# Small attention of two layers in one phase each, on transposed scores with 32-row head tiles

**Profiler page.** How to read it: one execution, slowest core, us unless ns; L and a number is a source line. 1 busy time by engine, 2 the same in 40 slices (tenths; PEclk the granted TensorE clock), 3 DMA queues, 4 the chain that set the end, 5 groups by cost and what they waited for, 6 DMA issues and landing times. The chain is left out here.

```text
span 1278.7 us, 20377 instructions
## 1 busy us (share of the span) xinstructions
PE 1099.1 (86%) x7638; PEld 895.2 (70%) x7638; DVE 752.4 (59%) x1879; ACT 566.6 (44%) x1013; POOL 246.0 (19%) x269
## 2 busy tenths in 40 slices
PE   6968889779889789999799999774688979889898
PEld 3536777658758668888677777564676858768786
DVE  2356778766466465555566666476536747553644
ACT  3426777627437344444233333312336636434343
POOL 1210000032041033344200000151104022032442
PEclk9967999989999889999899999875799989979999
DMA  9400000000000022333000000100100000022232
GB/s 351 144 2 1 2 2 2 1 1 1 1 1 2 15 87 87 92 97 101 16 1 2 2 2 2 40 1 0 34 1 1 2 1 1 1 87 87 87 103 75
DMA packets 17841, 49.02 MB, mean 38 GB/s; under 512 B 3088, under 2 KB 5264, under 8 KB 17616
## 3 DMA queue, kind: packets, MB, share of 16 engines
q1 hardware_dynamic: 17744, 47.72, 11.6%
HBM read 46.53 MB, written 1.05 MB: 37 GB/s over the span
## 5 line engine op out<-in xcount | busy, mean ns | idle before, releaser
L1119 POOL TENSOR_TENSOR p_WML<-p_raw,p_WMH 128x768 fp32r<-128x768 f32 x62 | 114.3, 1845 | 197.2 <-ACT p_WMH L1221 191.5
L1279 ACT ACTIVATE p_AHI<-p_A 128x512 fp32r<-128x512 f32 x62 | 39.2, 632 | 172.3 <-DVE p_A L1438 172.3
L202 POOL TENSOR_SCALAR rstds<-mvs 128x4 f32<-128x4 f32 x16 | 4.2, 260 | 560.7 <-DVE mvs L197 560.7
L892 PE MATMUL PS<-p_V,p_PTS 128*128 128x128 f32 x768 | 95.6, 275 | 0.0
L1438 DVE TENSOR_TENSOR p_A<-p_A,PS 128x512 f32<-128x512 f32 x62 | 42.6, 688 | 89.0 <-PE PS L1175 88.6
L892 PEld LDWEIGHTS PS<-p_V,p_PTS 128*128 128x128 f32 x768 | 91.0, 193 | 0.0
L954 ACT ACTIVATE p_E<-p_E 128x768 f32<-128x768 f32 x64 | 54.1, 846 | 70.9 <-DVE p_E L1020 70.9
L818 POOL TENSOR_SCALAR p_KMH<-p_QKH,CP 128x256 fp32r<-128x256 f32 x128 | 63.4, 514 | 97.1 <-PE PS L875 52.5
L583 PE MATMUL PS<-p_FT,p_PTS 128*128 128x128 f32 x512 | 67.5, 287 | 16.1 <-DVE XNS L732 14.3
L583 PEld LDWEIGHTS PS<-p_FT,p_PTS 128*128 128x128 f32 x512 | 63.2, 200 | 22.2 <-DVE p_PTS L768 20.9
L1012 DVE TENSOR_REDUCE p_mx<-PS 128x2 f32<-128x512 f32 x64 | 44.2, 691 | 57.0 <-PE PS L875 57.0
(11 more groups left out here) (442 smaller groups left out, 3213.0 us busy)
## 6 DMA issues: line engine op xcount, KB each, us to landing
p_raw<-in_moe SPq DMA_DIRECT2D x62, 448.0 KB, 3.2
p_fr<-in_fold SPq DMA_DIRECT2D x16, 512.0 KB, 3.9
p_raw<-in_wpack SPq DMA_DIRECT2D x8, 416.0 KB, 7.7
CP<-in_consts SPq DMA_DIRECT2D x1, 1726.0 KB, 12.5
XS<-in_x SPq DMA_DIRECT2D x1, 1024.0 KB, 15.2
W2R<-in_ffn SPq DMA_DIRECT2D x4, 256.0 KB, 4.7
p_W3R<-in_ffn SPq DMA_DIRECT2D x4, 256.0 KB, 3.5
out<-XS SPq DMA_DIRECT2D x8, 128.0 KB, 2.5
```

Of the source, the lines that this page charges most:

```text
L892: m = pe.matmul(PS[:, 6 + n % 2, at:at + P], PTS[:, n % 2, hh, c * P:c * P + P], V[:, 2 * j + kt].rearrange("p h d -> p (h d)")[:, lo:lo + ...
L1119: g.tensor_tensor(WML[:, n % RING, :], raw[:, n % RAW, 0:SEL], WMH[:, n % RING, 0:SEL].bitcast(F32), ALU.subtract).then_inc(s["w_lo"], 1)
```

**Starting point.**

| | us |
|---|---|
| median of 3 runs | 1288.71 (1272.35 to 1290.92) |
| the profiled execution | 1280.48 |
| its span, first to last instruction | 1278.7 |
| PE busy in the span | 1099.1 (86%) |
| DVE busy | 752.4 (59%) |
| ACT busy | 566.6 (44%) |
| POOL busy | 246.0 (19%) |

**Reference program.**

```python
# layer 0 (its norm is a layernorm followed by an RMS norm with weight w_ln1)
h = _rms(x, w_ln1)
q, k, v = (h @ wq + bq), (h @ wk + bk), (h @ wv + bv)     # 16 heads of 16
q, k = _rope(q, k)
scores = jnp.einsum('bqhd,bkhd->bhqk', q, k) * HEAD_DIM ** (-0.5)
scores = jnp.where(causal, scores, finfo.min)
attn = jax.nn.softmax(scores, axis=-1)
x = x + jnp.einsum('bhqk,bkhd->bqhd', attn, v).reshape(B, S, 256) @ wo
# layer 3: the same without rope, bias and RMS norm; k and v come from a context of
# 64 features; the result is added to x with a gate
```

**Patch.**

`small_attention(layer)` is now one phase for all four batches, and there are two such phases instead of four.

- Queries are kept twice for each unit of 8 heads (one batch, half of the heads), once with the even and once with the odd heads' rows zeroed (`par`), so a tile of 32 rows holds one head of a pair; keys are not masked. Only the buffers of four units exist; the projections of later units are done in the loop, each at a step of the table `LOOP`.
- The loop runs over 32 pairs. In step n PE starts the turned scores of pair n with the negated maxima (`turned_first`), and then alternates: two turned matmuls of pair n (row tiles of one parity of `n`), two score matmuls of pair n + 3 (the other two row tiles). After the 24 matmuls come four mask matmuls. The maxima are turned once in two pairs, the values (`values`, with 32-column tiles, V and ones) once in two pairs, the output once in a unit.
- Scores have one buffer (two banks), turned scores have one buffer (two banks), so scores wait for the maxima of the pair before (`mxd`) and turned scores for the exponential of the pair before (`ex`).
- ACT takes the exponential out of PSUM in four buffers `E`. In each step its queue holds the exponential, then on odd steps the copy of the turned maxima, then high parts, then on every fourth step the high part of the context.
- DVE's queue holds in each step the reductions of pair n + 3, the maxima, low parts, bias and rope, and once in a unit the reciprocal and the division of the context.
- In layer 0 the layernorm and the RMS norm are one factor (`stats_rms_gpsimd`, made in the stage before); the residual's plain layernorm is made in the loop.

```diff
+        def small_attention(layer):
+            NU, NP, NQ = 2 * B, 8 * B, 4 * B
+            AHEAD = 3
...
+                SC, ST, ND, OUT, AUX, MT = 0, 2, 4, 5, 6, 7
+                LOOP = [("q", 2, 0), ("k", 2, 1), ("q", 3, 2), ("k", 3, 3), ("v", 1, 4), ("t", 2, 5), ("t", 3, 6), ("q", 4, 8), ("k", 4, 10),
+                        ("q", 5, 12), ("v", 2, 13), ("k", 5, 14), ("q", 6, 16), ("k", 6, 18), ("q", 7, 20), ("v", 3, 21), ("k", 7, 22)]
...
+                        def scores(n, qt, n3, hh):
+                            u, p, rr = split_of(n)
+                            r = 2 * rr + hh
+                            rows = slice(32 * r, 32 * r + 32)
+                            left, right = ((QH, KH), (QH, KL), (QL, KH))[n3]
+                            lo, nk = (P, S) if qt else (0, P)
+                            pe.matmul(PS[:, SC + hh, lo:lo + nk], left[rows, u % 4, p, qt * P:qt * P + P], right[rows, u % 4, 0:nk],
+                                      start=n3 == 0 and qt == 1, stop=False, skip_group_check=True)
...
+                        def turned(n, kt, n3, hh):
...
+                            pe.matmul(PS[:, ST + hh, lo:hi], left[rows, u % 4, kt * P:kt * P + P], right[rows, u % 4, p, kt * P:S],
+                                      start=False, stop=False, skip_group_check=True)
...
+                        def values(q):
+                            for kt in range(2):
+                                lo, hi = (S, S + P) if kt else (0, S)
+                                for part in range(2):
+                                    for r in range(4):
+                                        left = OZ[:, 16 * p:16 * p + 32] if part else VZ[:, 2 * j + kt, 4 * o + r, 16 * p:16 * p + 32]
+                                        m = pe.matmul(PS[32 * r:32 * r + 32, ND, part * S + kt * P:part * S + S], left, E[:, (2 * q + r // 2) % 4, r % 2, lo:hi],
...
+                        for n in range(NP):
+                            m = n + AHEAD
+                            turned_first(n)
+                            if m < NP:
+                                scores_wait(m)
+                            for b in range(2):
+                                for n3 in range(3):
+                                    for hh in range(2):
+                                        turned(n, b, n3, hh)
+                                    if m < NP:
+                                        for hh in range(2):
+                                            scores(m, 1 - b, n3, hh)
+                            if m < NP:
+                                scores_mask(m)
+                            turned_mask(n)
+                            if n % 2 and (n + 1) // 2 < NQ:
+                                maxima((n + 1) // 2)
+                            for c, i in due(n):
+                                item(c, i)
+                            if n % 2 == 0 and n >= 2:
+                                values(n // 2 - 1)
+                            if n % 4 == 3 and n >= 7:
+                                output((n - 7) // 4)
...
-        for h in range(HALVES):
-            small_attention(0, h)
+        small_attention(0)
...
-        for h in range(HALVES):
-            small_attention(3, h)
+        small_attention(3)
```

More of the change, by code:

```diff
@@ new lines, in small_attention @@
+                if own:
+                    FIRST = [("t", 0, 4), ("t", 1, 5), ("q", 0, 6), ("k", 0, 7), ("q", 1, 4), ("k", 1, 5), ("v", 0, 2)]
+                else:
+                    FIRST = [("k", 0, 7), ("k", 1, 6), ("v", 0, 2), ("t", 0, 4), ("t", 1, 5), ("q", 0, 3), ("q", 1, 1)]
+                ITEMS = [(c, i) for c, i, _ in FIRST + LOOP]
+                BANK = [b for _, _, b in FIRST] + [AUX] * len(LOOP)
+                AT = {item: k for k, item in enumerate(ITEMS)}
+                QK = [item for item in ITEMS if item[0] in "qk"]
@@ new lines, in small_attention, with due, free_after, highs @@
+                QKAT = {item: k for k, item in enumerate(QK)}
+                def due(n):
+                    return [(c, i) for c, i, step in LOOP if step == n]
+                def free_after(k):
+                    return max([j + 1 for j in range(k) if BANK[j] == BANK[k]], default=0)
+                def highs(k):
+                    return sum(2 if c == "q" else 1 for c, _ in QK[:k])
+                def split_of(n):
+                    u, r = divmod(n, 4)
+                    return u, r // 2, r % 2
@@ new lines, in _ @@
+                        warm(pe, WARM["norm"], bank=0)
+                        if own:
+                            item("t", 0)
+                            item("t", 1)
+                            warm(pe, WARM["split"], bank=0)
+                        for c, i, _ in FIRST[2 if own else 0:]:
+                            if not own and (c, i) == ("q", 0):
+                                warm(pe, WARM["split"], bank=0)
+                            item(c, i)
+                        for n in range(AHEAD):
+                            scores_wait(n)
+                            if n == 0 and not own:
+                                pe.wait_ge(s["aux_v"], AT["q", 1] + 1)
+                            for qt in (1, 0):
+                                for n3 in range(3):
+                                    for hh in range(2):
+                                        scores(n, qt, n3, hh)
+                            scores_mask(n)
@@ new lines, in _ @@
+                        for c, i, _ in FIRST:
+                            high(c, i)
+                        maxima(0)
+                        for n in range(NP):
+                            exps(n)
+                            if n % 2 and (n + 1) // 2 < NQ:
+                                maxima((n + 1) // 2)
+                            for c, i in due(n):
+                                high(c, i)
+                            if n % 4 == 1 and n >= 5:
+                                context_hi((n - 5) // 4)
+                            if own and n % 8 == 5 and n >= 13:
+                                squares((n - 13) // 8)
@@ L1063, in experts @@
+                        context(NU - 1)
+                        context_lo(NU - 1)
+                        residual(B - 1)
         def experts(layer):
```

589 lines of the change are left out of this document (345 added, 244 removed).

**Effect.** The edit saved 5.1% of the run time.

| | before | after |
|---|---|---|
| median of 4 runs, us | 1289.72 (1272.35 to 1290.92) | 1223.51 (1212.04 to 1234.8) |
| span of the profiled execution | 1278.7 | 1210.3 |
| layer 0's stage (both halves before) | 184.3 | 148.6 |
| layer 3's stage (both halves before) | 161.6 | 137.2 |
| setup, which the change leaves alone | 83.4 | 74.9 |

The ratio is 0.9487, with a 95% interval of 0.9424 to 0.9549; 1226 us were predicted. The two stages give 35.6 + 24.4 = 60.0 of the 68.4 us between the two spans, and the setup gives 8.5. All other stages stand within 1 us of each other. Split as in the prediction, the loops grew from 211 to 222 us and everything else in the stages (starts, ends and barriers) fell from 135 to 64: that is where the 60 us come from. No run here takes that part back by itself; the experiments are on the loop and the starts.

A forecast was written before the change was run, and what follows sets the result against it. PE bounds the old loop, while serial starts and ends cost 135 us. Stages of 149 and 132.5 us against 346 save 64.5, less 6.5 correction: 1280.5 - 58 = 1222, median 1226 us; 8-in-10 range 1195 to 1265.

The forecast's parts named there:

- The block: One pair's turned and score matmuls, four masks and tile-shape changes on PE: 1.55 us.
- the first bound: Block's quads: four 32-row matmuls of 256 columns at once take 0.12 us; the other bound was 0.24, two by two.
- Rival 1: Block: four row groups go two by two, 0.70 us more in each of 58 blocks, +40 us, 1262 to 1266; chance 0.12.
- The gaps: Between blocks: 1.35 us PE wait on odd steps for exp and maxima copy; values fill 1.4 us on even steps.
- The context's chain: Every fourth step: reciprocal delays ACT's context copy and the next exp; 3.4 us lost in layer 0, 1.5 in layer 3.
- the walk through the queues: Loop queues followed step by step: 0.4 us lost on steps without a projection, 1.8 us where the transposes come.
- The loops: The 32 pairs of each layer, blocks, gaps, projections and queue losses: 115 us in layer 0, 102 in layer 3.
- Starts and ends: Before and after each loop: starts of 22 us in layer 0 and 18 in layer 3, ends 12 us with the barrier.
- The correction of 3%: Added to the loops, 6.5 us, because latent attention's step took 4.38 us where the same adding gave 4.2.
- The raw sum: Both new stages, 149 and 132.5 us, together 281.5 against 346 before: 64.5 us less.
- rival 4: Low PE clock: 3.1 us a pair become 6.2, 1424 us if always low; decided by mean clock under 0.83; chance 0.08.
- The median: Whole program: old median 8 us above the profiled execution; new median put halfway above 1222, at 1226 us.

The follow-up runs named there:

- e1_ahead4: Changed kernel with the block's scores four pairs ahead instead of three, so both matmul kinds share two row groups; ratio to before 1.0117.
- e3_norecip: Changed kernel with the reciprocal of the softmax sums replaced by a plain copy; ratio to before 0.9543, stages 143.5 and 131.9 us.
- h_fill: Changed kernel with warming matmuls filling PE's waits around the first three score pairs of both layers; ratio to before 0.9462, stages 147.7 and 134.5 us.
- e15_best: Changed kernel with values cut in two over even and odd steps, squares at step 8k+7 and warming matmuls in the starts; ratio to before 0.9558.
- e2_noalt: Changed kernel with all twelve turned matmuls ahead of all twelve score matmuls in each block, instead of alternating; ratio to before 0.977.
- a_after: The changed kernel run once more, unaltered; ratio to before 0.9502, stages 151.0 and 137.5 us.

**Why the prediction was right, by its own steps.**

- **The block**: 1.55 us predicted, 1.07 + 4 x 0.11 = 1.51 measured. Four row groups share 0.12 us, as the first bound had it. By the Trainium skill (TensorE: Matmul & The Clock Gate, Part 3), four row tiles of K=32 together reach 3.07 times the rate of one, not 4, which would have made the block 0.2 us longer; this case's runs don't bear that out: pairs on two groups start 0.12 us apart in e1_ahead4, and the same pairs on four groups at once keep that pace. Rival 1, which e1_ahead4 turned into a kernel, was priced at 0.70 us a block, as measured, and so at +40 us for both layers; its steps measured +34, since three steps a layer have room for it.
- **The gaps**: 1.35 us for odd steps made 2.90, measured 2.85; even steps 4.38, measured 4.46, and 2.96 without a projection, measured 3.05. The odd gap itself was 1.34 against 1.35, and this is luck in part: the prediction's own terms (1.06 and 0.38 for the copy) add up to 1.44, not 1.35. The hand-overs were right (0.31 us from the last mask's start to the exp, 0.05 from the copy to PE); what is less is the copy, which adds 0.27, because it starts before the exp ends.
- **The context's chain**: 3.4 us in layer 0, measured 3.3 (e3_norecip without the end). The place was wrong: the bank that the values overwrite, and at pairs 14 and 22 the squares on ACT, which the walk through the queues had left out. In layer 3 the size was wrong too: 1.5 us predicted, 3.7 measured, most of it PE's wait for the bank of the projections.
- **The loops**: 115 us predicted for layer 0; 112.8 + 2.6 for the last pair = 115.4 measured. Two things cancel in it: step 0 holds no values yet and takes 3.27 us at the upper clock (h_fill) where the sum counts 4.38, and the lower clock made 4.81 of it. For layer 3 102 against 106.5: its odd steps fit (2.86). Of the 4.5 us, 2.2 are the context's chain, and 2.3 the clock: 4.14 and 3.19 instead of 3.75 and 2.86 at the first two steps (step 0 again holds no values and takes 2.91 at the upper clock, in e15_best), 4.37 instead of 2.84 at the last.
- **Starts and ends**: 22 and 22.6 us, 18 and 19.4, and 12 each against 10.6 and 11.4 counted the same way. h_fill shows layer 3's missing 1.4 us, and a bit more, to be the lower clock in the wait behind the projections.
- **The correction of 3%** (6.5 us) was no property of the steps, which needed none. The raw sum was 281.5, the stages took 285.9 and 288.5. What lies between is layer 3 (137.2 against 132.5; layer 0's 148.6 meets the 149): its context's chain, 2.2 us, and for the rest the clock, which I had thought of only as a rival for the whole stage (rival 4): 0.94 and 0.90 against the 0.95 or higher that I named. Right in size by luck, wrong in its cause.
- **The median**: 8 us were added for the difference between the profiled execution and the median of before, halved to 4. Both kernels' times scatter by some 20 us for a reason that lies mostly outside the change (below), so this was a guess that came out well. Of the 68.4 us between the two spans, 8.5 are that scatter and none of the prediction's.

**What to carry to other kernels.**

In this kernel row tiles of 32 pay in full only if neighbouring instructions in the queue stand on different row groups; a change of one in the distance between two interleaved loops was worth 34 us by its steps, and all of the gain with the longer starts and the lower clock that came with it. Work that fills another engine's wait is free only there: moving it to a full step costs all of it, and a gap that already holds other work is smaller than the trace's idle time on the neighbouring step. For a late value, look for who overwrites the buffer, not only for who reads the result. And compare single steps at the same granted clock before a gain is put down to an edit: of the 13.6 us of the best version only 3 were its edits to the steps.

**What the runs showed of the hardware that was not expected.**

- Matmuls on idle row groups start before earlier ones that wait for busy groups (320.13 against 320.24 to 320.41 in e2_noalt).
- The moment at which PE's clock rises in the setup differs between executions of the same instructions. The groups by line in 24 to 50 us, first of the changed kernel, then of e1_ahead4 (mean ns behind the comma):

```profile
L369 PE MATMUL PS<-p_fr 128*32 128x256 f32 x36 | 10.3, 413 | 0.0
```

```profile
L369 PE MATMUL PS<-p_fr 128*32 128x256 f32 x20 | 9.6, 634 | 0.0
```

  One of these takes 634 ns up to some moment and 379 ns from then on; the moment was 30.6 us in the first profile of the changed kernel, 49.7 in that of before, 86 in a_after, and never within the setup in e1_ahead4, whose setup took 95.8 us. That is where 8.5 of the 68.4 us came from, and most of the scatter between the profiled executions.

  It is the clock, although the granted clock of e1_ahead4 reads 1.00 over its setup (window 50 to 95.8 us), where the matmuls take 634 ns all the time. In each trace the record of the clock has its first entry at a rise to the upper level (29.4 us in the changed kernel, 48.4 before, 86.2 in a_after), within 1.3 us of the moment where the matmuls get faster, and in e1_ahead4 only at 102.5, behind the setup. Ahead of that first entry the column simply reads 1.00. In e15_best the first entry comes at 15.6 us and the clock falls back at 19.0, so that the column is on record for the rest of the setup. Its windows over 24 to 50 and 77 to 81 us, and the group by line in each:

```profile
24.00:50.00 26.00, 25.62 (x77) 13.86 (x77) 8.82 (x14) 10.08 (x26) 13.99 (x9) 0.50 0.57 189
L369 PE MATMUL PS<-p_fr 128*32 128x256 f32 x20 | 9.6, 634 | 0.0
```

```profile
77.00:81.00 4.00, 4.00 (x23) 2.53 (x22) 2.84 (x9) 1.88 (x6) 0.00 (x0) 1.00 0.00 0
L369 PE MATMUL PS<-p_fr 128*32 128x256 f32 x8 | 2.1, 385 | 0.0
```

  634 ns go with the lower level and about 380 with the upper one. What sets the moment of the rise stays open.
